# Cross-attention with a key bias: PV in bursts of four key blocks, three rotating transpose banks, exp bias from VectorE's minimum, reciprocals as a power on GpSimd

## The diff under test

- PV: the 8 key blocks of a group are multiplied in two bursts of four, at every fourth tile; the other tiles have none.
- Transposes: the two halves of all tiles take the three banks in turn. Half 0 of a tile now waits for ScalarE's copy of the tile two before, half 1 for VectorE's copy of the tile before.
- Exp bias: VectorE scales by -5.657 and takes the minimum, which is the exp bias; ScalarE's exponential has scale -1. GpSimd's small scaling goes away.
- Reciprocals: VectorE's reciprocal per tile goes away. GpSimd raises the row sums of two tiles to the power -1 in one instruction and then normalises both tiles.

```diff
--- before.py
+++ after.py
@@ -423,8 +423,8 @@
     NQ, NKT = T // P, S // P
     TILES = B * NQ
     LAG = 4
-    PV0 = NQ + LAG + 2
-    KEYS_AT = ((0,), (1, 2), (3,), (4,), (5,), (6,), (7,), ())
+    PV0 = NQ + LAG + 1
+    KEYS_AT = ((), (), (), (0, 1, 2, 3), (), (), (), (4, 5, 6, 7))
     NX = 8
     QW = T // 4
     with ExitStack() as c:
@@ -439,8 +439,9 @@
         k_pack = sb("k_pack", [P, B, S], F32R)
         v_sb = sb("v_sb", [P, B, NKT, DH])
         xs = sb("xs", [P, NX, S])
-        row_max, exp_bias = sb("row_max", [P, NX]), sb("exp_bias", [P, NX])
+        exp_bias = sb("exp_bias", [P, NX])
         row_sum, inv_sum = sb("row_sum", [P, NX]), sb("inv_sum", [P, NX])
+        minus_one = sb("minus_one", [P, 2])
         probsT = sb("probsT", [P, 2, NKT, T])
         y_stage = proj.y_stage
         scores_ps = c.enter_context(nc.psum_tensor("scores_ps", [P, 2, S], F32))
@@ -451,15 +452,16 @@
         pack_loaded = [sem(f"pack_loaded{b}") for b in range(B)]
         v_loaded = [sem(f"v_loaded{b}") for b in range(B)]
         bias_loaded = [sem(f"bias_loaded{i}") for i in range(NQ)]
-        scores_ready, biased, exp_bias_ready = sem("scores_ready"), sem("biased"), sem("exp_bias_ready")
+        scores_ready, biased = sem("scores_ready"), sem("biased")
         exp_ready, inverted, normalised, pT_ready = sem("exp_ready"), sem("inverted"), sem("normalised"), sem("pT_ready")
-        dve_copied, act_copied = sem("dve_copied"), sem("act_copied")
+        dve_copied, act_copied, const_ready = sem("dve_copied"), sem("act_copied"), sem("const2")
         pv_ready, y_taken = sem("pv_ready"), sem("y_taken")
         y_stored = proj.y_stored
         block = c.enter_context(nc.Block())
 
         def pT_bank(j, half):
-            return j % 2 if half else 2
+
+            return (2 * j + half) % 3
 
         def copy_half(eng, copy, done, h, j, half):
 
@@ -535,32 +537,24 @@
 
         @block.gpsimd
         def _(pool):
-            def normalise(n, i):
-
-                wait_apart(pool, inverted, n + 1)
-                pool.tensor_scalar(xs[:, i, :], xs[:, i, :], inv_sum[:, i:i + 1], 0.0, ALU.mult, ALU.add
-                                   ).then_inc(normalised, 1)
+            pool.memset(minus_one[:, :], -1.0).then_inc(const_ready, 1)
+            pool.wait_ge(const_ready, 1)
 
             def body(h):
-                for j in range(TILES):
-                    n, i = TILES * h + j, j % NX
-                    wait_apart(pool, biased, n + 1)
-                    pool.tensor_scalar(exp_bias[:, i:i + 1], row_max[:, i:i + 1], -INV_SCALE, 0.0, ALU.mult, ALU.add
-                                       ).then_inc(exp_bias_ready, 1)
-                    if not (isinstance(h, int) and n < 2):
-                        normalise(n - 2, (j - 2) % NX)
+                for j in range(0, TILES, 2):
+                    pair, i = (TILES // 2) * h + j // 2, j % NX
+                    pool.wait_ge(exp_ready, 2 * pair + 2)
+                    pool.tensor_tensor(inv_sum[:, i:i + 2], row_sum[:, i:i + 2], minus_one[:, :], ALU.pow
+                                       ).then_inc(inverted, 1)
+                    wait_apart(pool, inverted, pair + 1)
+                    for k in (i, i + 1):
+                        pool.tensor_scalar(xs[:, k, :], xs[:, k, :], inv_sum[:, k:k + 1], 0.0, ALU.mult, ALU.add
+                                           ).then_inc(normalised, 1)
 
             repeat(pool, H, body)
-            for i in (NX - 2, NX - 1):
-                normalise(TILES * H - NX + i, i)
 
         @block.vector
         def _(dve):
-            def invert(n, i):
-
-                dve.wait_ge(exp_ready, n + 1)
-                dve.reciprocal(inv_sum[:, i:i + 1], row_sum[:, i:i + 1]).then_inc(inverted, 1)
-
             def body(h):
                 for j in range(TILES):
                     n = TILES * h + j
@@ -570,15 +564,11 @@
                     wait_count(dve, pT_ready, 2 * (n - NX + 1))
                     wait_apart(dve, scores_ready, n + 1)
                     dve.tensor_tensor_reduce(out=xs[:, j % NX, :], in0=scores_ps[:, j % 2, :], in1=bias_sb[:, qt, :],
-                                             scale=1.0, scalar=-3.4e38, op0=ALU.add, op1=ALU.max,
-                                             accum_out=row_max[:, j % NX:j % NX + 1]).then_inc(biased, 1)
+                                             scale=-INV_SCALE, scalar=3.4e38, op0=ALU.add, op1=ALU.min,
+                                             accum_out=exp_bias[:, j % NX:j % NX + 1]).then_inc(biased, 1)
                     copy_half(dve, dve.tensor_copy, dve_copied, h, j, 0)
-                    if not (isinstance(h, int) and n < 2):
-                        invert(n - 2, (j - 2) % NX)
 
             repeat(dve, H, body)
-            for i in (NX - 2, NX - 1):
-                invert(TILES * H - NX + i, i)
             for j in range(LAG):
                 copy_half(dve, dve.tensor_copy, dve_copied, H, j, 0)
             dve.wait_ge(proj.wp_loaded, 16)
@@ -608,8 +598,8 @@
                 for j in range(TILES):
                     n, i = TILES * h + j, j % NX
                     b, qt = j // NQ, j % NQ
-                    act.wait_ge(exp_bias_ready, n + 1)
-                    act.activation(xs[:, i, :], xs[:, i, :], ACT.Exp, bias=exp_bias[:, i:i + 1], scale=INV_SCALE,
+                    act.wait_ge(biased, n + 1)
+                    act.activation(xs[:, i, :], xs[:, i, :], ACT.Exp, bias=exp_bias[:, i:i + 1], scale=-1.0,
                                    accum_out=row_sum[:, i:i + 1]).then_inc(exp_ready, 1)
                     copy_half(act, copy, act_copied, h, j, 1)
                     if not (isinstance(h, int) and h == 0 and b < 2):
@@ -639,11 +629,18 @@
                                      start=True, stop=True)
                 last.then_inc(scores_ready, 1)
 
+            def bank_free(n, j, half):
+
+                u = 2 * j + half
+                before = u - 3 if u >= 3 else (63, 61, 62)[u] - 2 * TILES
+                tile = n - j + before // 2
+                if not (isinstance(tile, int) and tile < 0):
+                    pe.wait_ge(act_copied if before % 2 else dve_copied, tile + 1)
+
             def transposes(n, j):
                 pe.wait_ge(normalised, n + 1)
-                for half, copied in enumerate((dve_copied, act_copied)):
-
-                    wait_count(pe, copied, n - 1 if half == 1 else n)
+                for half in range(2):
+                    bank_free(n, j, half)
                     for k in range(4):
                         kt = 4 * half + k
                         last = pe.transpose(pT_ps[:, pT_bank(j, half), k * P:(k + 1) * P],
```

## The computation

```python
attn = jnp.einsum('bhqd,bhkd->bhqk', q, k)
attn = attn + position_bias            # (1, 16, 1024, 1024)
attn = attn / SCALE                    # SCALE = 32 ** -0.5
attn = jax.nn.softmax(attn, axis=-1)
y = jnp.einsum('bhqk,bhkd->bhqd', attn, v)
```

## Baseline

| | |
|---|---|
| time before, median of 3 runs | 2212.46 us (2212.09 to 2214.63) |
| span of the profiled execution | 2210.5 us |
| busy share, whole span: TensorE, VectorE, ScalarE, GpSimd | 97%, 70%, 54%, 38% |
| 450 to 800 us (attention), busy: TensorE, VectorE, ScalarE, GpSimd | 348.48, 322.85, 296.98, 223.73 us of 350.00 |
| granted TensorE clock in that stretch | 1.00 |
| attention, from one tile's scores to the next: no PV block, one, two | 1.61, 2.06, 2.49 us |

### Profiler output for the unedited kernel

One profiled execution on the slowest core, in us unless ns is written; L12 is line 12 of the kernel. 1 busy time (PEld: TensorE's weight loads), 2 busy tenths in 40 slices (PEclk: granted clock), 3 DMA queues, 4 the chain that ended last, 5 costly groups with the idle time before them and its releaser, 6 DMA issues. The chain is left out here.

```text
span 2210.5 us, 44054 instructions
## 1 busy us (share of the span) xinstructions
PE 2141.0 (97%) x14112; PEld 1566.2 (71%) x14112; DVE 1550.5 (70%) x2811; ACT 1183.7 (54%) x2067; POOL 845.0 (38%) x1147
## 2 busy tenths in 40 slices
PE   7999979999999999999999998988999999999999
PEld 5888856666666666666666665866888887888887
DVE  6354449999999999999999996444555564556553
ACT  1222248888888888888888886231222222222222
POOL 1122126666666666666666665651101011011010
PEclk9999989999999999999999999998999999999999
DMA  6665385544545544555644442775334334344341
GB/s 242 234 236 182 153 242 163 159 107 136 155 139 160 165 116 129 145 149 150 168 127 130 131 150 87 271 261 186 133 129 153 127 121 155 99 152 147 106 134 58
DMA packets 163205, 342.02 MB, mean 155 GB/s; under 512 B 19250, under 2 KB 52018, under 8 KB 161074
## 3 DMA queue, kind: packets, MB, share of 16 engines
q1 hardware_dynamic: 115570, 265.39, 40.1%
q10 hardware_dynamic: 47552, 75.52, 9.3%
HBM read 265.34 MB, written 75.50 MB: 154 GB/s over the span
## 5 line engine op out<-in xcount | busy, mean ns | idle before, releaser
L612 ACT ACTIVATE xs<-xs,exp_bias 128x1024 f32<-128x1024 f32 x512 | 588.3, 1149 | 173.6 <-POOL exp_bias L548 165.0
L572 DVE CUSTOM_DVE_ANT_0 xs<-scores_ps,bias_sb 128x1024 f32<-128x1024 f32 x512 | 625.8, 1222 | 78.2 <-PE scores_ps L637 77.2
L541 POOL TENSOR_SCALAR xs<-xs,inv_sum 128x1024 f32<-128x1024 f32 x512 | 576.1, 1125 | 264.4 <-DVE inv_sum L562 264.2
L649 PEld LDWEIGHTS pT_ps<-ident,xs 128*128 128x128 f32 x4096 | 440.0, 141 | 219.1 <-issue 211.8
L649 PE MATMUL pT_ps<-ident,xs 128*128 128x128 f32 x4096 | 557.5, 279 | 8.7 <-DVE probsT L474 4.0
L637 PE MATMUL scores_ps<-k_pack,q_pack 128*128 128x512 f32 x1024 | 367.4, 441 | 13.1 <-DMA k_pack<-k_scr 12.2
L1051 ACT ACTIVATE h_full<-h_ps,b_sb 128x512 f32<-128x512 f32 x128 | 88.1, 688 | 529.0 <-PE h_ps L1117 529.0
L474 DVE COPY probsT<-pT_ps 128x512 f32<-128x512 f32 x512 | 351.4, 686 | 18.1 <-PE pT_ps L649 18.0
L1117 PE MATMUL h_ps<-zT,w_hi 128*128 128x512 f32 x1024 | 318.4, 392 | 11.3 <-DVE w_lo L1074 9.1
L661 PE MATMUL y_ps<-probsT,v_sb 128*32 128x256 f32 x4096 | 312.4, 389 | 0.6 <-ACT y_stage L599 0.6
L1086 DVE TENSOR_TENSOR h_lo<-h_full,h_hi 128x512 fp32r<-128x512 f32 x128 | 95.1, 743 | 298.3 <-ACT h_hi L1054 298.3
(11 more groups left out here) (93 smaller groups left out, 2263.4 us busy)
## 6 DMA issues: line engine op xcount, KB each, us to landing
bias_sb<-bias SPq DMA_DIRECT2D x128, 512.0 KB, 5.7
q_pack<-q_scr SPq DMA_DIRECT2D x128, 256.0 KB, 4.8
k_pack<-k_scr SPq DMA_DIRECT2D x128, 256.0 KB, 5.3
w_raw<-W1c SPq DMA_DIRECT2D x128, 256.0 KB, 2.7
w_raw<-W SPq DMA_DIRECT2D x128, 256.0 KB, 2.9
k_scr<-qk_out ACTq DMA_DIRECT2D x32, 512.0 KB, 3.4
q_scr<-qk_out ACTq DMA_DIRECT2D x32, 512.0 KB, 7.6
cin<-ctxT SPq DMA_DIRECT2D x8, 1024.0 KB, 5.5
```

Of the source, the lines that this page charges most:

```text
L541: pool.tensor_scalar(xs[:, i, :], xs[:, i, :], inv_sum[:, i:i + 1], 0.0, ALU.mult, ALU.add).then_inc(normalised, 1)
L572: dve.tensor_tensor_reduce(out=xs[:, j % NX, :], in0=scores_ps[:, j % 2, :], in1=bias_sb[:, qt, :], scale=1.0, scalar=-3.4e38, op0=ALU.add ...
L612: act.activation(xs[:, i, :], xs[:, i, :], ACT.Exp, bias=exp_bias[:, i:i + 1], scale=INV_SCALE, accum_out=row_sum[:, i:i + 1]).then_inc(ex ...
L649: last = pe.transpose(pT_ps[:, pT_bank(j, half), k * P:(k + 1) * P], xs[:, j % NX, kt * P:(kt + 1) * P], ident[:, :])
```

## Measured

About level: a run takes 0.28% more time than it did.

The changed kernel takes 2218.72 us (median of 8 runs, 2215.27 to 2222.57), the kernel before 2212.65 us (8 runs, 2212.09 to 2214.63). The ratio is 1.0028, with a 95% interval of 1.0018 to 1.0038. The profiled execution took 2215.27 us, span 2213.4 us.

A forecast was written before the change was run, and what follows sets the result against it. TensorE bounds the kernel before; VectorE holds the tiles after a burst. Four tiles take 3.35 + 4.99 = 8.34 us, 0.11 more, 13 us over some 122 periods, less 1 to 3: 2221 us, between 2190 and 2238.

The forecast's parts named there:

- TensorE sets the pace before the change: In attention, TensorE's starts follow each other without a wait in tiles with PV: 2.06 us a tile, 8.23 for four.
- A visit costs 0.17 us beyond its blocks: On TensorE, each visit to PV costs some 0.17 us beyond its blocks; the change drops five of seven per eight tiles.
- The reading that it waited: In the old tile without PV, transposes start 0.79 us after scores, not 0.64: 0.15 us waiting for VectorE's previous copy.
- The burst tile, 3.35 us: TensorE's tile with four PV blocks takes 0.64 + 0.60 + 3 x 0.43 + 0.82 = 3.35 us.
- VectorE idles in the burst and needs 1.75 us a tile after it: VectorE's copy waits for transposes behind the burst; without the reciprocal it still needs 1.15 + 0.60 = 1.75 us a tile.
- Three short tiles, 4.99 us: Three tiles without PV after a burst take 4.99 us through VectorE's copies, where TensorE alone wants 4.4.
- The hand-over from the copy's end to the fifth transpose: In the third short tile, 0.14 us from VectorE's second copy to TensorE's second half of transposes.
- The predicted 13 us for the steady part: Four tiles of attention take 8.34 us, 0.11 more than before; over some 122 periods that is 13 us.
- VectorE alone in the chain: After a burst only VectorE's work and copies delay the short tiles' transposes, 4.99 us for three.
- GpSimd's normalising: The normalising lies off the path; no size was given.
- The ramp and the exp chain give back 1 to 3 us: A faster ramp, with VectorE 0.07 us shorter per tile, and a shorter chain to the exp give back 1 to 3 us.
- The way to the other side: VectorE's copies come in time in short tiles: four tiles about 7.8 us, near 2165 us; half gives 2190; faster 0.28.

## Afterwards

### Why the prediction was right, and which of its terms were off

**The main cause.** The bursts bunch TensorE's PV work on every fourth tile and leave three short tiles between them. TensorE could do a short tile in 1.34 us, but VectorE needs 1.74 us a tile, and it can't use the burst to get ahead: after it has added the bias to the burst tile's scores, its copy waits 0.8 to 0.95 us for the transposes behind the burst. So the three short tiles take 1.34 + 1.82 + 1.74 = 4.90 us, and with a burst tile of 3.36 us four tiles take 8.26 us against 8.23 before. That the bunching is the cause, and not the new hand-overs, was shown by the runs: the bursts alone in the old kernel took 2285.89 us (one run; before: 2213.55), the changed kernel with PV spread again 2206.08, and with bursts of two blocks at every second tile, where every short tile takes its 1.34 us, 2159.12 us. The 6 us of the result are thus what is left of two large amounts: 72 us that the bursts cost by themselves, and 67 us that the rest of the change gives back under them.

**TensorE sets the pace before the change: right.** Its starts follow without a wait in tiles with PV, at 2.06 us.

**A visit costs 0.17 us beyond its blocks: too small.** The prediction took 0.64 us from scores to transposes where no PV lies between, as to PV; the trace after shows 0.55, and 0.79 from such transposes to the next scores. The unheld short tile is 1.34 us, not 1.46 to 1.49. A burst tile of 3.36 us is then 2.02 us more, for four blocks of 0.43, which leaves 0.30 us for the visit. In the old kernel the tile without PV took 1.61 us, so it waited 0.27 us for VectorE's copy, where the prediction read 0.15; in the changed kernel with PV spread again, the same tile takes 1.34 us. The reading that it waited was right, and only its size was off. It cost the forecast nothing, since the short tiles do not run at TensorE's pace.

**The burst tile, 3.35 us: right** (3.35 to 3.40).

**VectorE idles in the burst and needs 1.75 us a tile after it: right** (1.74).

**Three short tiles, 4.99 us: 0.09 too much.** The prediction followed VectorE from the burst to the end of its copy of the second short tile, and from there to the end of the third tile's transposes. VectorE's terms stand in the trace: 0.86 us from the scores to its first bias add, 1.75 for a tile, 1.15 for the next bias add and 0.69 for the copy. The hand-over from the copy's end to the fifth transpose was 0.05 us, not 0.14: that number came from a wait ahead of the first transpose. Over some 124 periods the 0.09 is 11 us. The predicted 13 us for the steady part were 7 in the trace (66.28 - 65.81 = 0.47 us in each of 15 heads). Part of the difference was made up by a term that the prediction had at nothing: a head is 0.2 us longer than eight periods of 8.26. Of this 0.16 us lie between the last scores of a head and the first of the next (1.90 us against 1.74), where the profile shows no wait and the cause stays open. The other 0.04 us are the rotation, which doesn't close over a head: in the burst tile, the transposes of a head's first tile wait for ScalarE's copy of the tile just before (3.40 us against 3.36).

**VectorE alone in the chain: half right.** The prediction named only VectorE. ScalarE is as close: the third short tile's transposes start when ScalarE's copy of the tile two before is done. Its last four transposes then wait for VectorE's copy, which ends some 0.1 us later in the chain. With VectorE's copy cut from 0.69 to 0.42 us, by leaving half of its columns out of the result, the time fell only to 2203.06 us; the estimate for VectorE's pace alone was 2153. With ScalarE's copy cut as well, from 0.58 to 0.36, it was 2178.47 (one run). Both chains begin at VectorE's first bias add behind the burst, for which the exponential waits too (1.11 us), so the exp bias, which the prediction put off the path, stands in the chain that ends just ahead of VectorE's. For GpSimd's normalising the profile lists no wait of TensorE between 450 and 1330 us; there the prediction holds.

**The ramp and the exp chain give back 1 to 3 us: right in size.** From the first scores to the last PV attention is 4.98 us longer, where the steady part alone is 7 us longer, so its two ends give back some 2 us. In them are 1.9 us in the first head (61.75 against 63.61 us) and 0.5 between the last scores and the last PV (10.95 against 11.48). How much of that is VectorE's shorter tile and how much the later start of PV, no run separates.

**The way to the other side was real, but not for this kernel.** The prediction said that the time would be far lower if the copies came in time in the short tiles. In the changed kernel they don't; with bursts of two they do. Its size was low: with short tiles of 1.34 us four tiles would take 3.36 + 4.02 = 7.38 us and not 7.8, and 7.8 us over 122 periods would make some 2160 us, not 2165.

**Where luck came in.** The steps of the forecast add up to 10 to 12 us more than before, and it said 8.5; the medians differ by 6.1 and the spans of the two profiled executions by 2.9. The 11 us too much for the short tiles were offset in part by the 3 us at the heads' edges, and by a median that lies above the profiled execution. So the mechanism and the burst tile are shown, but that the number came within 3 us is partly luck.

**What the other parts are worth.** With PV spread, banks, exp bias and power together save 7 us; under bursts they save 67 (2285.89 against 2218.72). The rotation has most of that: with the transposes in the old order of the same three banks, where the first half of every tile has one bank to itself, the changed kernel takes 2280.07 us (one run). Perfetto Trace Analysis in the Trainium skill says, under "Matmuls", that independent matmul groups should rotate through PSUM banks, so that copying one out overlaps the next group's matmuls. The runs agree, with those 61 us; they also show that a rotation over three banks that does not close over the 64 halves of a head costs a wait of 0.7 us a head with PV spread and 1 us with bursts of two.

**What stays open.** By the start of the next stage the trace after is 4.6 us behind, at its end 2.9 us; the medians differ by 6.1, and the changed kernel spreads over 7.3 us between runs where the kernel before spreads over 2.5. The profiled execution was the fastest of its kernel, so one trace doesn't show where the rest lies. A rotation that closes over a head, and the exp bias and the power each by itself, were not tried.

### What to carry to other kernels

A pipeline whose mean work per tile is set by one engine keeps that engine's pace only if the next engine can hold it in every stretch that the buffers don't bridge, not on average. Before choosing how long a burst is, compare a short tile with the second engine's time per tile (1.34 against 1.74 us here, so each short tile puts VectorE 0.40 us behind), and then a whole period: with bursts of two, VectorE has caught up after each pair of tiles (3.48 against 3.83 us). Grouping saves its switches only up to the length at which the next engine is still covered; here two blocks in place of four saved 60 us. And where a wait is removed on one engine, look for the one that ends just behind it: here ScalarE's copy kept most of what a shorter VectorE copy offered.

### What the runs showed of the hardware

- Between two kinds of matmul TensorE's cost depends on the pair: 0.55 us from the scores' start to transposes, 0.64 to PV; transposes to the next scores 0.79 us where they follow scores and 0.82 to 0.85 where they follow PV. A visit of PV costs 0.30 us beyond its blocks, nearly twice what the old trace seemed to say, because a wait hid in the tile it was compared with. With bursts of two it is 0.29 us (2.49 - 1.34 - 2 x 0.43).
- A power of two columns on GpSimd takes 0.70 us (128x2), one of four columns 1.01 us (128x4, in the stage after attention of the kernel before). Taken in pairs, with 2.23 us for the two normalisations, it fits under 8.26 us for four tiles.
- A copy out of PSUM on VectorE takes 0.42 us for 256 columns and 0.69 for 512, on ScalarE 0.36 and 0.58: by an estimate from a straight line through the two sizes, about 0.15 us doesn't depend on the size, so half the columns take more than half the time.
- TensorE's granted clock was 1.00 from 450 to 1330 us in both kernels, also with 8 transposes a tile and with the new waits, and 0.988 over the whole span in both, so the clock has no part in the result.
